# One of eight cores: TensorE tiles of the z13 and p3 projections, GpSimd gates in p2, and filler multiplies

### What is the reference?

```python
def _L1(z1, z2, z3, ...):
    a = _ln(jnp.transpose(z1, (0, 2, 3, 1)), ln1_w, ln1_b)
    b_ = _ln(jnp.transpose(z2, (0, 2, 3, 1)), ln2_w, ln2_b)
    c = _ln(jnp.transpose(z3, (0, 2, 3, 1)), ln3_w, ln3_b)
    r = a
    z12 = _lin(a, l1_w, l1_b) * jax.nn.sigmoid(_lin(a, g1_w, g1_b))
    z13 = _lin(a, l2_w, l2_b) * jax.nn.sigmoid(_lin(a, g2_w, g2_b))
    p2 = _lin(b_, l3_w, l3_b) * jax.nn.sigmoid(_lin(b_, g3_w, g3_b))
    p3 = _lin(c, l4_w, l4_b) * jax.nn.sigmoid(_lin(c, g4_w, g4_b))
    t1 = jnp.einsum('bikc,bkjc->bijc', p2, z12)
    t2 = jnp.einsum('bikc,bjkc->bjic', p3, z13)
    z = t1 + t2
    z = jax.nn.sigmoid(_lin(r, g5_w, g5_b)) * _lin(_ln(z, ln5_w, ln5_b), l5_w, l5_b)
    z = jax.nn.elu(z)
    return jnp.transpose(z, (0, 3, 1, 2))

x = x + _L0(_gn(x), fc_w, fc_b)
x = x + _L1(_gn(x), z2, z3, ...)
return x
```

### What does the change do?

Two functions, `by_halves` and `turned_ap`, pick out the sets z13 and p3. Their units are transposed in eight pieces of 64 partitions into two banks at once, copied to one of three SBUF buffers, and projected as sixteen products of 64 x 64 weights in four positions of the array, where eight of 64 x 128 stood. Units 16 to 23 of p2 have their linear part copied by ScalarE and are gated by GpSimd; VectorE does the whole second norm before its first gate, which is that of unit 24. `keep_clock` multiplies the identity by itself (512 columns, two TensorE instructions each) into a bank that nobody reads, around the first group norm, in eight slots of the mixing and after it. The statistics of the last chunks of p2 move to earlier slots, a sigmoid is taken on one column at the end of the mixing, and in z13 and p3 ScalarE copies a transposed unit ahead of a sigmoid where it was behind it.

```diff
--- before.py
+++ after.py
@@ -279,7 +279,7 @@
         MIX_WB = [3, 2, 0, 1]
 
         GN_STATS = CHUNKS_SET // 2
-        MIX_STATS = {GN_STATS + 1: 13, GN_STATS + 2: 22, GN_STATS + 3: MIXSLOTS - 1}
+        MIX_STATS = {GN_STATS + 1: 13, GN_STATS + 2: 20, GN_STATS + 3: MIXSLOTS - 5}
 
         BY_DVE = [UNITS_SET + e for e in (6, 7)]
         DVE_SCALES = [UNITS_SET + e for e in range(12, UNITS_SET, 3)]
@@ -291,6 +291,8 @@
         Z3_IN_TRIANGLE = range(Z3_IN_B + 2, CHUNKS_SET)
         ROOT_3_AFTER, TURN_AFTER = 6, (8, 9)
 
+
+        LIN_UNITS = 3 * UNITS_SET // 4
 
         last_p2 = CHUNKS_SET - 1
         s_order = [0, 1, 2, 3, *(("x", k) for k in X_S), *range(4, last_p2), *range(CHUNKS_SET, 2 * CHUNKS_SET),
@@ -354,6 +356,14 @@
             if s == Z12:
                 return view(of_x, (n * CHUNK_UNITS + u) * UNIT * 2, [[1, UNIT], [UNIT, 2], [0, C]])
             return view(of_x, n * 2 * UNIT + u, [[ROWWIN, WB // 2], [WB // 2 * ROWWIN, 2], [0, C]])
+
+        def by_halves(unit):
+
+            return set_of(unit) in (Z13, P3)
+
+        def turned_ap(unit):
+
+            return g5_out[unit % 3] if by_halves(unit) else aT[unit % 2]
 
         def p2_out(unit):
 
@@ -482,6 +492,12 @@
                         pool.tensor_tensor(x, x, factor_ap(unit, rstd_p, rstd_3, rstd_x), ALU.mult).then_inc(pool_scaled, 1)
 
 
+                def gate_copied(u):
+                    pool.wait_ge(lin_r, u + 1)
+                    shape = [[C * UNIT, 2], [UNIT, C], [1, UNIT]]
+                    pool.tensor_tensor(p2_out(u), view(lin[u % 2], 0, shape), view(sg[u % 2], 0, shape),
+                                       ALU.mult).then_inc(gated, 1)
+
                 half = UNITS_SET // 2
                 for u in range(half // 2):
                     normalize(u)
@@ -491,11 +507,14 @@
                         normalize(u + half // 2)
                     elif u >= CHUNK_UNITS + 2 and u + half // 2 - 2 < half:
                         normalize(u + half // 2 - 2)
-                    pool.wait_ge(lin_r, u + 1)
-                    shape = [[C * UNIT, 2], [UNIT, C], [1, UNIT]]
-                    pool.tensor_tensor(p2_out(u), view(lin[u % 2], 0, shape), view(sg[u % 2], 0, shape),
-                                       ALU.mult).then_inc(gated, 1)
-                for unit in range(half, 4 * UNITS_SET):
+                    gate_copied(u)
+
+                for unit in range(half, UNITS_SET):
+                    normalize(unit)
+                pool.wait_ge(st_A, 32 * len(X_A))
+                for u in range(half, LIN_UNITS):
+                    gate_copied(u)
+                for unit in range(UNITS_SET, 4 * UNITS_SET):
                     if unit not in BY_DVE:
                         normalize(unit)
 
@@ -532,6 +551,11 @@
 
             @block.tensor
             def _(pe):
+                def keep_clock(n, b):
+
+                    for _ in range(n):
+                        pe.matmul(bank[b], ident, view(ident, 0, [[0, UNIT], [1, P]]), start=True, stop=True)
+
                 def group_mean(x, o, n):
 
                     pe.wait_ge(gn_in, n)
@@ -546,10 +570,21 @@
                 def turn(unit):
 
                     scaled(pe, unit)
-                    wait(pe, evac, unit - 1)
                     x = unit_ap(unit, [[1, UNIT * TILE]])
+                    if not by_halves(unit):
+                        wait(pe, evac, unit - 1)
+                        for t in range(UNIT):
+                            ins = pe.transpose(bank[unit % 2][:, t * P:(t + 1) * P], x[:, t * TILE:(t + 1) * TILE], ident)
+                        ins.then_inc(turned, 1)
+                        return
+                    wait(pe, evac, unit)
                     for t in range(UNIT):
-                        ins = pe.transpose(bank[unit % 2][:, t * P:(t + 1) * P], x[:, t * TILE:(t + 1) * TILE], ident)
+                        for px in range(2):
+                            half_px = slice(px * C, (px + 1) * C)
+                            o = bank[px][:, t * C:(t + 1) * C]
+                            if set_of(unit) == Z13:
+                                o = view(bank[px], t * COLS, [[P, 2], [1, COLS]])
+                            ins = pe.transpose(o, x[half_px, t * TILE:(t + 1) * TILE], ident[half_px, half_px])
                     ins.then_inc(turned, 1)
 
                 def project(unit):
@@ -558,13 +593,14 @@
                     at, free = slot_banks(g)
                     pe.wait_ge(evac, unit + 1)
 
-                    wait(pe, lin_r if unit < UNITS_SET // 2 else gated, free)
+                    wait(pe, lin_r if unit - 2 < LIN_UNITS else gated, free)
+                    parts = ((0, slice(0, C)), (1, slice(C, P)), (0, slice(C, P)), (1, slice(0, C)))
                     for t in range(UNIT):
-                        for h in range(2):
+                        for h, px in parts if by_halves(unit) else ((0, slice(0, P)), (1, slice(0, P))):
                             half_rows = slice(h * C, (h + 1) * C)
-                            x = aT[unit % 2][half_rows, t * P:(t + 1) * P]
+                            x = turned_ap(unit)[half_rows, t * P + px.start:t * P + px.stop]
                             w = view(W_OF[s][half_rows, :], h * C, [[TILE, 2], [1, C]])
-                            o = ps[:, at + h * BANK + t * P:at + h * BANK + (t + 1) * P]
+                            o = ps[px, at + h * BANK + t * P:at + h * BANK + (t + 1) * P]
                             ins = pe.matmul(o, x, w, start=True, stop=True)
                     ins.then_inc(proj, 1)
 
@@ -619,8 +655,13 @@
                     if u + 2 < UNITS_SET // 2:
                         turn(u + 2)
                     project(u)
+                for k, n in ((NXCHUNK - 2, 5), (NXCHUNK - 1, 5), (NXCHUNK, 1)):
+                    pe.wait_ge(x_bn, 4 * k)
+                    keep_clock(n, 7)
                 group_mean(view(x_mv, 0, [[2, WB]]), 0, 1)
+                keep_clock(1, 7)
                 group_mean(gq[:, 0:WB], WB, 2)
+                keep_clock(3, 7)
                 pe.wait_ge(gn_in, 3)
                 pe.matmul(bank[small_bank][:, 2 * WB:3 * WB], fcw, gq[:, WB:2 * WB], start=True, stop=True).then_inc(gn_mm, 1)
 
@@ -639,8 +680,12 @@
                         x = xr[k][:, (2 * b + part) * BANK:(2 * b + part + 1) * BANK]
                         ins = pe.matmul(ps[:, at:at + BANK], mix_w[k // PER_WB + WB // 2 * b], x, start=True, stop=True)
                     ins.then_inc(mixed, 1)
+                    if MIXSLOTS - 10 <= m < MIXSLOTS - 2:
+                        keep_clock(1, 0)
                     if m >= MIXSLOTS - 2:
                         turn(half + m - MIXSLOTS + 2)
+                pe.wait_ge(x1_r, MIXSLOTS - 2)
+                keep_clock(3, 7)
 
                 for u in range(half, UNITS_SET):
                     turn(u + 2)
@@ -650,7 +695,7 @@
                     project(u)
                     if u == half:
                         group_mean(gq[:, 0:WB], 3 * WB, 4)
-                    if u == half + 1:
+                    if u == half + 2:
                         group_mean(gq[:, 0:WB], 4 * WB, 5)
 
                 for e in range(2, 8):
@@ -709,16 +754,20 @@
 
                         dst = view(zT[wb % 2], e * UNIT * M, [[P, COLS], [M, UNIT], [1, M]])
                         src = view(bank[unit % 2], 0, [[1, COLS], [P, UNIT], [COLS, M]])
+                    elif s == P2:
+                        dst, src = aT[unit % 2], bank[unit % 2]
+                        if unit >= 2:
+                            act.wait_ge(proj, unit - 1)
                     else:
-                        dst, src = aT[unit % 2], bank[unit % 2]
+                        dst = view(turned_ap(unit), 0, [[P, UNIT], [C, 2], [1, C]])
+                        src = view(ps, 0, [[C, UNIT], [BANK, 2], [1, C]])
                         if s == Z13:
 
-                            dst = view(dst, 0, [[COLS, UNIT], [P, M], [1, COLS]])
-                            src = view(src, 0, [[P, UNIT], [COLS, M], [1, COLS]])
-                        if unit % UNITS_SET >= 2 or s == P3:
-                            act.wait_ge(proj, slots_of(unit - 2) + 1)
-                        elif s == Z13:
-                            act.wait_ge(g5_st[unit % 2], 16 * g5_stores(unit % 2))
+                            dst, src = turned_ap(unit), view(ps, 0, [[BANK, 2], [1, 2 * P]])
+                        if s == Z13 and unit % UNITS_SET < 3:
+                            act.wait_ge(g5_st[unit % 3], 16 * g5_stores(unit % 3))
+                        else:
+                            act.wait_ge(proj, slots_of(unit - 3) + 1)
                     act.activation(dst, src, ACT.Copy).then_inc(evac, 1)
 
                 def sigmoid(g):
@@ -804,15 +853,20 @@
                     for n in MIX_STATS:
                         if m == MIX_STATS[n]:
                             root(n)
+                            if n == last_p2:
+
```

(55 more changed lines are left out.)

### Where does the old version spend its time?

The page is one execution under the profiler, slowest core; times in us unless marked ns, Lnnn a source line. Parts: engine busy times, 40 slices in busy tenths (PEclk is TensorE's granted clock), DMA queues, the critical chain, the costliest instruction groups (busy, mean ns, idle before and its releaser), DMA issues.

```text
span 485.1 us, 9664 instructions; the slowest of 8 cores (476.8 to 485.1 us)
## 1 busy us (share of the span) xinstructions
PE 407.3 (84%) x3472; PEld 318.1 (66%) x3472; DVE 383.6 (79%) x949; ACT 276.8 (57%) x574; POOL 272.8 (56%) x239
## 2 busy tenths in 40 slices
PE   0786474897999699899998899999999998990993
PEld 0365363432334588677787898888888887990992
DVE  2988888686999864777779892799999975799695
ACT  1056553264676656677876354666666664334694
POOL 0699493050426428999900390487777840940397
PEclk9999987698999669999999999999999999996798
DMA  8969994099998709456857810544455506607834
GB/s 224 335 234 280 332 338 181 0 249 324 295 320 286 243 21 334 150 173 236 284 192 222 259 64 0 175 151 140 151 172 174 176 1 110 153 1 188 245 147 201
DMA packets 48598, 94.12 MB, mean 194 GB/s; under 512 B 18724, under 2 KB 35494, under 8 KB 40872
## 3 DMA queue, kind: packets, MB, share of 16 engines
q1 hardware_dynamic: 27304, 72.54, 46.9%
q10 hardware_dynamic: 21248, 20.97, 13.6%
HBM read 68.34 MB, written 25.17 MB: 193 GB/s over the span
## 4 chain that ended last, share of the span: by engine, by line
PE 55%; DVE 13%; POOL 10%; DMA 8%; ACT 6%; issue 4%; ACTq 1%; SPq 1%; POOLq 0%; DVEq 0%
PE ps L568 18%; PE ps L552 13%; PE ps L583 8%; PE ps L593 7%; DMA arena<-x 7%; DVE arena L884 6%; PE ps L640 5%; POOL arena L503 3%; POOL arena L482 2%; POOL arena L531 2%; POOL arena L479 2%; ACT arena L794 2%; DMA arena<-matrices 2%; ACT arena L791 1%; PE ps L696 1%
## 5 line engine op out<-in xcount | busy, mean ns | idle before, releaser
L479 POOL TENSOR_TENSOR arena<-arena 128x512 f32<-128x512 f32 x126 | 151.9, 1223 | 158.1 <-DVE arena L902 82.1
L568 PE MATMUL ps<-arena 64*128 64x128 f32 x1536 | 116.2, 293 | 1.1 <-ACT arena L722 1.1
L568 PEld LDWEIGHTS ps<-arena 64*128 64x128 f32 x1536 | 97.7, 195 | 18.0 <-issue 16.2
L552 PE MATMUL ps<-arena 128*128 128x128 f32 x512 | 86.7, 295 | 19.9 <-ACT arena L722 12.8
L730 ACT ACTIVATE arena<-ps 128x512 f32<-128x512 f32 x96 | 57.4, 598 | 65.2 <-PE ps L568 50.6
L552 PEld LDWEIGHTS ps<-arena 128*128 128x128 f32 x512 | 57.0, 147 | 39.5 <-issue 26.9
L950 DVE TENSOR_TENSOR arena<-ps,arena 128x512 f32<-128x512 f32 x80 | 54.9, 687 | 34.6 <-ACT arena L730 34.0
L722 ACT ACTIVATE arena<-ps 128x512 f32<-128x512 f32 x128 | 75.8, 594 | 2.4 <-PE ps L552 2.2
L935 DVE TENSOR_TENSOR arena<-arena 128x512 f32<-128x512 f32 x73 | 76.1, 1053 | 0.1
L640 PE MATMUL ps<-arena 128*128 128x512 f32 x128 | 63.6, 646 | 5.7 <-ACT arena L794 5.7
L482 POOL TENSOR_TENSOR arena<-arena 128x512 f32<-128x512 f32 x55 | 59.6, 1084 | 4.3
(11 more groups left out here) (116 smaller groups left out, 403.8 us busy)
## 6 DMA issues: line engine op xcount, KB each, us to landing
arena<-z SPq DMA_DIRECT2D x24, 1024.0 KB, 6.6
arena<-x SPq DMA_DIRECT2D x16, 1024.0 KB, 21.0
x_cols<-arena ACTq DMA_DIRECT2D x16, 512.0 KB, 4.1
x_rows<-arena ACTq DMA_DIRECT2D x16, 512.0 KB, 6.0
arena<-x_cols SPq DMA_DIRECT2D x8, 1024.0 KB, 5.1
arena<-x_rows SPq DMA_DIRECT2D x8, 1024.0 KB, 5.8
sg_d<-arena ACTq DMA_DIRECT2D x16, 256.0 KB, 5.2
arena<-x_cols SPq DMA_DIRECT2D x16, 256.0 KB, 6.9
```

What stands on the lines that cost most here:

```text
L479: pool.tensor_tensor(x, x, factor_ap(unit, shift_p, shift_3, shift_x), ALU.add).then_inc(shifted, 1)
L552: ins = pe.transpose(bank[unit % 2][:, t * P:(t + 1) * P], x[:, t * TILE:(t + 1) * TILE], ident)
L568: ins = pe.matmul(o, x, w, start=True, stop=True)
```

### How fast was the old version?

| | us |
|---|---|
| median of 3 runs (lowest to highest) | 487.74 (486.47 to 488.54) |
| profiled execution, its own time | 486.85 |
| span of its slowest core | 485.1 |
| PE busy in the span | 407.3 (84%) |
| DVE busy | 383.6 (79%) |
| ACT busy | 276.8 (57%) |
| POOL busy | 272.8 (56%) |

### What happened to the run time?

The edit cost 2.0% of the run time.

The kernel became slower: 497.01 us median (495.15 to 500.46) against 487.11 us (485.18 to 488.54) of the kernel before on the same chip, a ratio of 1.0205 with a 95% interval of 1.0171 to 1.0239. The forecast was 478 us, and the time lies above its range. The profiled execution has a span of 496.9 us on its slowest core; the one of before had 485.1 us.

A forecast was written before the change was run, and what follows sets the result against it. The kernel was taken as bounded by different engines in turn, TensorE in z13/p3 and the second norm in p2. Terms -9.5 -5 +4.5 -2 = -12 us, less some 2 for new waits, gave 478 us, range 467 to 489.

The forecast's parts named there:

- the one on p2: In p2, eight units gated by GpSimd let units pass from about 165 us at 1.8 us: minus 5 us.
- The step on z13 and p3: In z13 and p3, half transposes and quarter tiles shorten units until VectorE sets the pace: minus 9 to 10 us.
- the fillers: Filler multiplies cost time in the mixing, plus 4.5 us, and keep the clock up before it, minus 2 us.
- a little earlier: At the end of p2, GpSimd begins scaling z12 units sooner; counted within the minus 5 us.
- minus 2 us ahead of the mixing: Fillers before the mixing keep the clock up, so its first eight passes lose their slowness (5.98 us, normally 3.9).
- plus 4 to 5 us in it: In eight mixing slots, a filler adds about 0.9 us to 2.3, making 2.9: plus 4 to 5 us.
- the 1.54: In z13 and p3, VectorE's gate (0.60 us) and scale (0.94 us) together set 1.54 us a unit.
- The forecast of the other side: In z13/p3, small passes cost nearly full ones or quarter tiles fail to overlap: kernel about 496 us; slower given 0.12.

The follow-up runs named there:

- the p2 part alone: Kernel before plus GpSimd gates for units 16 to 23, ScalarE linear copies, norm first on VectorE, earlier statistics and early sigmoid: 497.19 us, ratio 1.0134.
- the fillers alone: Kernel before plus `keep_clock` and all its calls, nothing else of the change: 494.4 us, ratio 1.0088.
- the tiles alone: Kernel before plus the z13 and p3 part: half transposes, quarter tiles, three copy buffers, copy ahead of sigmoid: 486.7 us, ratio 0.9925.

### Why was the prediction wrong?

The kernel was forecast about 10 us faster (478 us) and came out about 10 us slower (497 us). The step that failed is the one on p2: eight units gated by GpSimd and the second norm worked out first were booked at minus 5 us, and that part alone made the kernel 1.3% slower, some 6.5 us. That is 11 to 12 of the 19 us between forecast and measurement. The step on z13 and p3 (minus 9.5 booked, about minus 3.7 alone) is some 6 of them, and the fillers (plus 2.5 booked, about plus 4.3 alone) some 2. These are estimates from the ratios of the three parts.

**The main cause of the slowdown is the eight p2 units gated by GpSimd.** With the p2 part alone the kernel took 497.19 us against 490.1 before (1.3% more), the largest of the three parts: the fillers alone cost 0.9% and the tiles alone gained 0.75%. With four gates in place of eight it took 488.39 against 487.15 (0.2%, interval -0.04 to 0.46%). The prediction put GpSimd "a little earlier" at the z12 units. It looked at when VectorE would have the norm ready and not at when GpSimd would be free. The norm was ready sooner, 18.4 us after the start of p2's second half against 21.6. But each of the eight gates takes GpSimd 1.27 us and waits for ScalarE, whose sigmoid, copy of the linear part and copy of the next unit, with two table loads of 1.28 us for the root, come one behind the other; so GpSimd turned to z12 only at 25.5 us (21.7 before). z12 starts on time and then runs dry, because GpSimd needs 2.15 us for shift and scale of a z12 unit, no less than TensorE's 2.08 us a unit, and a lead that is lost is not soon made up. z12 took 70.6 us instead of 66.4, and 65.8 with four gates. The run with four also has four fewer copies of the linear part on ScalarE, so it shows what the last four units cost, and the traces that it is GpSimd that z12 lacks.

**The gain of 5 us in p2 was never there.** The prediction took the norm to be what holds p2 and let units pass at 1.8 us from its start. From the first product of p2's second half to the first of z12 it took 42.7 us before, 42.4 with eight gates on GpSimd and 43.1 with four, where GpSimd was at the z12 units 3.3 us sooner than before. In these kernels the square root and its two table loads stand on ScalarE ahead of the copy of a transposed unit: TensorE waited 3.1 us for it with eight gates and 2.6 with four, and the products of the unit behind took 2.08 us instead of 1.16, at the lower clock. The fillers alone did more for p2: 40.9 us, at a granted clock of 0.94 in the mean of the cores where the kernel before had 0.85.

**Alone, the p2 part also cost in the mixing, which the prediction did not count.** It took 71.0 us with this part alone, against 68.4 to 68.6 us in two kernels without it on the same chip. The last slot is 1.9 us of it: ScalarE stands 0.94 us, takes the square root of the statistics (0.34 us), loads the sigmoid table (1.28 us), and TensorE waits 1.60 us for it. Which of the two, the earlier statistics or the earlier sigmoid, is to blame was not separated. In the whole change this cost is hidden: the mixing took 70.2 us, and 70.0 with the fillers alone.

**The fillers were mis-sized at one end.** The prediction booked minus 2 us ahead of the mixing for a faster clock and plus 4 to 5 us in it. The second came out: the last ten slots went from 20.6 to 24.6 us. Its terms did not quite: a slot with a filler took 2.57 us and not 2.9, and the slots it stretched took 2.1 in the mean and not 2.3. The first had a wrong sign. The clock did stay at its upper level (1.00, where it was 0.63), and the first slot fell from 3.54 to 1.80 us, but the fillers stood in front of the group mean and of the product behind it: from the end of the statistics to the first mixing product 10.4 us instead of 7.5. The fillers alone made the kernel 0.9% slower, and 0.8% still without the first eleven, since the four that stayed ran at half clock and took 7.2 us instead of 3.6. What the clock gave back beside that first slot was the norm in p2, 1.8 us sooner.

**The z13 and p3 step was right on TensorE's pace and wrong on what would hold it.** The prediction expected TensorE to need 1.35 to 1.5 us a unit (it needs 1.43), VectorE to hold it at about 1.54, and the stage to gain 9 to 10 us. It gained 4.5 us with this part alone (102.8 against 107.3) and 1.9 in the whole change. VectorE did not hold it there: with half transposes and the products in the old form the same VectorE, GpSimd and loads carried the stage in 93.0 us. In that kernel VectorE does set the pace, at 1.46 us a unit; the 1.54 counted 0.08 twice, as the scale and the gate behind it overlap. With quarter tiles TensorE stood still instead. The trace of the kernel after has five stops of 1.0 to 2.3 us on its slowest core in which the engine waits for nothing but issue. Each begins shortly after a transfer of 16,384 bytes on the instruction queue began, and ends 2.2 to 2.5 us after that:

```
instruction transfer starts   TensorE stops   goes on   (us)
326.04                        326.28          328.34
333.95                        334.74          336.19
355.10                        355.11          357.44
380.55                        381.11          383.01
401.63                        402.91          403.91
```

The stage fetched 20 such blocks, against 10 to 11 before and 13 with the old products, which had 40% fewer instructions than the quarter tiles (24 products and transposes and 24 weight loads a unit, where there were 40 and 40). So what held the quarter tiles is, by these traces, the supply of TensorE's instructions; size and number of the products changed together, and no run changed the number alone. The kernel with the old products took 475.72 us against 490.1, a gain of 3.1%, where the quarter tiles gained 0.75%. Of the 9.8 us between the two in the stage (102.8 less 93.0) some 4.4 are stops (gaps above 0.6 us: 7.6 and 3.2 us in the mean of the cores). The rest is not taken apart by a run; it goes with this, that TensorE passes a unit in 1.43 us at best with quarter tiles and in as little as 1.21 with the old products, so that one can make up for a stop and the other cannot. After a stop the clock can fall as well: in the mean of the cores 3.4 us of the stage ran at its lower level of 1.2 GHz, both with this part alone and in the whole change, and none in the kernel before or with the old products. The page "Runtime: NRT & Kernel Launch" of the Trainium skill, section "Terms", calls an engine's instruction memory a FIFO that is refilled in 16 KiB blocks; the block size in the trace agrees. Why single blocks come late is open. A 1 MB load of units was issued 4.3 to 5.5 us ahead of each of the five late blocks, and such loads take 4.8 to 5.9 us to land, so a block may queue behind them; but eight of the other fifteen blocks started as long after such a load, and TensorE did not stop at them. No run took the loads away.

**Why the quarter tiles pass a unit no faster.** The products themselves are a little shorter: 0.84 us from the start of the first to that of the last, where the old ones take 0.89. But TensorE loses time where the size of its tile changes. From the start of the last transpose to that of the first product it is 0.20 us in the kernel before (128 x 128 to 64 x 128), and 0.20 back; with quarter tiles 0.15 (64 x 128 to 64 x 64) and 0.20 back. With half transposes and the old products both are 64 x 128, and it is 0.03 us, and 0.08 back where nothing holds the engine. So most of what the half transposes can save comes from one tile size for both, and the quarter tiles gave that up again. The page "TensorEngine Tiling (Array Packing)" of the Trainium skill, section "Key Properties", says that changing the tiling mode drains TensorE; these traces agree.

**The sum.** The three parts alone measured 0.9925, 1.0134 and 1.0088; their product is 1.0146, and the whole change is 1.0205. The missing 0.6% is about 2.9 us, and the intervals of the four ratios together leave some 0.7%, so it is not clear of noise. z13 with p3 is 2.6 us longer in the whole (105.4) than with its part alone (102.8), on another chip; why the stops are longer together (9.3 us of gaps above 0.6 us in the mean of the cores, against 7.6) stays open.

**The forecast of the other side** named a unit of 1.85 us, by passes that do not overlap. The kernel did end on that side and near that time, 497 us, but by chance: units passed in 1.43 us, and the time went elsewhere.

### What carries over to other kernels?

When work moves to another engine, ask what that engine does next and when it would have been free: GpSimd was idle in p2, but it was about to become the one that sets the next stage: with four gates the kernel was 0.2% slower, with eight 1.3%. When a wait is taken away, look for the next one: the norm was ready 3 us sooner, and p2 took as long as before, behind ScalarE and a lower clock. When a product is cut into smaller tiles, count the instructions per microsecond and the changes of tile size beside the columns: half transposes in the tile size of the products (with a third copy buffer and the copy ahead of the sigmoid) gained 3.1%, and quartering the products on top gave back three quarters of it. A filler that keeps a clock up is in order with the engine's real work, so it has to end before that work is ready.

### What did the runs show of the hardware?

- Changing between tile sizes cost TensorE time at every change, read from the start of one instruction to that of the next: 0.20 us between 128 x 128 and 64 x 128, either way; 0.15 us from 64 x 128 to 64 x 64 and 0.20 back; 0.03 and 0.08 us where transposes and products both had 64 x 128.
- Eight float32 transposes of half height (64 columns streamed), in pairs on two row halves, began within 0.24 us; four of full height (128 columns) within 0.38 us.
- Sixteen product instructions with 64 x 128 weights began within 0.89 us and thirty-two with 64 x 64 weights within 0.84 us: the same columns, 2,560 instructions instead of 1,536 of this line in the kernel, and a unit of 1.43 us at best where 1.21 was reached.
- TensorE at one product and one weight load every 36 ns (40 of each in 1.43 us) stood still five to ten times in 105 us (gaps above 0.6 us, one of them as in the kernel before); at 24 of each a unit, 1.45 us, it did so two or three times in 93 us.
- A filler of 512 float32 columns takes 0.88 us at the upper clock (eleven took 9.71 us) and 1.77 us at the lower one (5.32 us for three).
